# Fetching one step's source rows with SyncE, row by row, in every second round of a GNN max scan

## The edit

In the 14 rounds 3, 5, ..., 29 the gather of step 27 of the round is left out of POOL's work. SP fetches its 128 rows instead: it loads the row numbers, 32 at a time, from a small DRAM table (`sidx_d`, filled once in the head by a DMA of POOL) into 32 registers and issues one DMA of 1 KB for each row, into the buffer `stage`. It does so 11 rows at a time, ahead of each store of a group, over 12 groups, so that in most of the scan SP issues 128 more DMAs in two rounds. ACT's copy of the pair (26, 27) is split in two in these rounds, and its second half reads `stage`. `junk` gives up half its room, and two semaphores alternate between the steps.

```diff
--- before.py
+++ after.py
@@ -55,6 +55,9 @@
 SLOTS = 7
 LEAD = 21
 HOTS = 2 * SLOTS
+BYSP = tuple(range(3, PG - 2, 2))
+SPG, SPK = 3, GO[4] - 1
+SPROWS = 11
 DESCS = 4096
 BD = (1, 3, 4, 6)
 BA = ((0, 2), (5,))
@@ -122,6 +125,7 @@
 
         res_d = nc.dram_tensor("res_d", (NP, C), F32, kind="Internal").ap()
 
+        sidx_d = nc.dram_tensor("sidx_d", (len(BYSP), P), I32, kind="Internal").ap()
         runs = nc.dram_tensor("runs", (N + P * WIN, C), F32, kind="Internal").ap()
         wsp = nc.dram_tensor("wsp", (NE, P, 2 * EW), F32, kind="Internal").ap()
         srcT_d = nc.dram_tensor("srcT_d", (PG, NPE * P), F32, kind="Internal").ap()
@@ -279,13 +283,14 @@
         w1h = plan.at("w1h", [P, KC, C], F32R, high_place(6) + KC * C * 4)
         w1l = plan.at("w1l", [P, KC, C], F32R, high_place(6) + 2 * KC * C * 4)
 
-        p2 = sub(places["free"], ("tab", 4 * (Q + 1) * 4), ("junk", 2 * Q * 2), ("sel", P * 4), ("ids", 2 * NPE * P * 4),
+        p2 = sub(places["free"], ("tab", 4 * (Q + 1) * 4), ("junk", Q * 2), ("stage", C * 4), ("sel", P * 4), ("ids", 2 * NPE * P * 4),
                  ("cnt", 6 * NT * 4), ("zr", P * 2), ("node", NT * 4), ("nodef", NT * 4),
                  ("nodeneg", NT * 4), ("from", NT * 4), ("upto", NT * 4), ("next", 64), ("fixi", 64), ("iof", P * 4), ("ones", P * 4))
         tabh = plan.at("tabh", [P, 4, Q + 1], BF16, p2["tab"])
         tabl = plan.at("tabl", [P, 4, Q + 1], BF16, p2["tab"] + 8 * (Q + 1))
         junk = plan.at("junk", [P, Q], BF16, p2["junk"])
         dig = plan.at("dig", [P, WIN], I32, places["acc"])
+        stage = plan.at("stage", [P, C], F32, p2["stage"])
         sel = plan.at("sel", [P, 2, P], BF16, p2["sel"])
         iof = plan.at("iof", [P, P], F32, p2["iof"])
         w_from = plan.at("w_from", [P, NT], F32, p2["from"])
@@ -319,7 +324,7 @@
         s_zero, s_idn, s_w1s, s_wh, s_wl, s_bb, s_sgn = (sem("s_" + k) for k in "zero idn w1s wh wl bb sgn".split())
         s_mv, s_sd, s_rs, s_h0, s_T, s_hi, s_lo = (sem("s_" + k) for k in "mv sd rs h0 T hi lo".split())
         s_Z, s_z, s_xr, s_store = sem("s_Z"), sem("s_z"), sem("s_xr"), sem("s_store")
-        s_bnd, s_src = sem("s_bnd"), sem("s_src")
+        s_bnd, s_src, s_sidx = sem("s_bnd"), sem("s_src"), sem("s_sidx")
         s_bnv, s_bsd = sem("s_bnv"), sem("s_bsd")
         HEAD_ONLY = s_x + [s_vec, s_w1, s_rg, s_rb, s_zero, s_idn, s_w1s, s_wh, s_wl, s_bb, s_sgn, s_mv, s_sd, s_rs, s_h0, s_T, s_hi, s_lo,
                            s_Z, s_z, s_xr, s_store]
@@ -403,6 +408,9 @@
                 with nc.allow_non_contiguous_dma(reason="127 single elements, once"):
                     pool.dma_start(next_i[0:P - 1, :], bass.AP(io["dst"].tensor, WIN, [[WIN, P - 1], [1, 1]])).then_inc(s_dst, 16)
                 windows(pool, src_i, io["src"], s_src)
+                with nc.allow_non_contiguous_dma(reason="single elements, once"):
+                    pool.dma_start(sidx_d, bass.AP(io["src"].tensor, STEPS * BYSP[0] + SPK, [[2 * STEPS, len(BYSP)], [WIN, P]])
+                                   ).then_inc(s_sidx, 16)
 
                 pool.memset(ones[:], 1.0).then_inc(s_idn, 1)
                 pool.memset(zr[:], 0.0)
@@ -411,6 +419,7 @@
                 pool.wait_ge(s_h0, 1)
                 pool.tensor_tensor(x_all[:, 0:TPC, :], x_all[:, 0:TPC, :], h0c[:], ALU.add).then_inc(s_xr, 1)
                 pool.wait_ge(s_src, 48)
+                pool.wait_ge(s_sidx, 16)
 
             @block.scalar
             def _(act):
@@ -620,6 +629,7 @@
         s_st = [sem(f"s_st{k}") for k in range(NG)]
         s_ids, s_ch, s_cp, s_from, s_sel, s_win, s_half, s_count, s_sums, s_prev, s_ends = (sem("s_" + k) for k in "ids ch cp from sel win half count sums prev ends".split())
         s_accS, s_back = sem("s_accS"), sem("s_back")
+        s_sp = [sem("s_sp0"), sem("s_sp1")]
         s_ohd, s_oha, s_ohf, s_ab, s_pe, s_acc0, s_idp = sem("s_ohd"), sem("s_oha"), sem("s_ohf"), sem("s_ab"), sem("s_pe"), sem("s_acc0"), sem("s_idp")
         s_tt, s_tst, s_tev, s_zh, s_zl, s_srcf, s_srcT, s_srcS, s_srcD = sem("s_tt"), sem("s_tst"), sem("s_tev"), sem("s_zh"), sem("s_zl"), sem("s_srcf"), sem("s_srcT"), sem("s_srcS"), sem("s_srcD")
         s_row, s_c4, s_c5, s_c6, s_c7, s_p2d = (sem(f"s_c{k}_") for k in range(6))
@@ -649,7 +659,11 @@
 
         def by_pool(i, g):
 
-            return GS[g] - (NPE if g == NG - 1 and 1 <= i <= PK else 0)
+            return GS[g] - (NPE if g == NG - 1 and 1 <= i <= PK else 0) - (1 if by_sync(i, g) else 0)
+
+        def by_sync(i, g):
+
+            return g == SPG and i in BYSP
 
         def hot(i, g, v):
 
@@ -718,7 +732,13 @@
                     if J >= 2:
                         i0, p0 = divmod(J - 2, PSLOT // 2)
                         act.wait_ge(s_ch, STEPS * (i0 + 1) + 2 * p0 + 2)
-                    act.activation(ps[:, RAWB[J % 2], :], ring[:, k:k + 2, :].rearrange("p s n -> p (s n)"), ACT.Copy).then_inc(s_cp, 1)
+                    if by_sync(i, SPG) and k + 1 == SPK:
+                        n = BYSP.index(i)
+                        act.activation(ps[:, RAWB[J % 2], 0:C], ring[:, k, :], ACT.Copy)
+                        act.wait_ge(s_sp[n % 2], 16 * P * (n // 2 + 1))
+                        act.activation(ps[:, RAWB[J % 2], C:2 * C], stage[:], ACT.Copy).then_inc(s_cp, 1)
+                    else:
+                        act.activation(ps[:, RAWB[J % 2], :], ring[:, k:k + 2, :].rearrange("p s n -> p (s n)"), ACT.Copy).then_inc(s_cp, 1)
 
                 def high(i):
                     wait(act, s_part, 16 * i + 16)
@@ -808,6 +828,23 @@
                 sp.dma_start(srcT_d.rearrange("g (s w) -> (g s) w", w=P), srcTs[:]).then_inc(s_srcD, 16)
                 sp.wait_ge(s_srcD, 16)
 
+                regs = [sp.alloc_register(f"row{j}") for j in range(32)]
+
+                def sync_rows(i, g):
+
+                    at = NG * i + g
+                    n = (at - (NG * (BYSP[0] - 2) + SPG + 1)) // (2 * NG)
+                    if not 0 <= n < len(BYSP):
+                        return
+                    first = (at - (NG * (BYSP[n] - 2) + SPG + 1)) * SPROWS
+                    if first == 0 and n:
+                        sp.wait_ge(s_cp, pair(BYSP[n - 1], SPK // 2) + 1)
+                    for p in range(first, min(first + SPROWS, P)):
+                        if p % 32 == 0:
+                            sp.load(regs, sidx_d[n:n + 1, p:p + 32])
+                        row = nc.s_assert_within(sp.snap(regs[p % 32]), 0, N - 1)
+                        sp.dma_start(stage[p:p + 1, :], runs[bass.ds(row, 1), :]).then_inc(s_sp[n % 2], 16)
+
                 def columns(i, h):
                     sp.dma_start(ids[:, bass.ds(h, 1), :].rearrange("p a n -> p (a n)"),
                                  srcT_d[bass.ds(i, 1), :].rearrange("a n -> (a n)").partition_broadcast(P)).then_inc(s_ids, 16)
@@ -848,6 +885,7 @@
                     if piece is not None:
                         fetch(i, *piece)
                     for g in range(NG):
+                        sync_rows(i, g)
                         store(i, g)
                         if g == 4 and piece is not None:
                             keep(i, *piece)
```

## What the kernel has to compute

```python
# x: (6250, 256), src and dst: (200000,), dst sorted
h = batch_norm(x @ w1.T + b1, g1, bt1)
diff = h[src] - h[dst]
m = jax.ops.segment_max(diff, dst, num_segments=N)
m = jnp.where(jnp.isfinite(m), m, 0.0)
hg = jax.nn.gelu(batch_norm(jnp.concatenate([h, m], axis=-1) @ wg.T + bg, gg, btg))
out = batch_norm(hg @ w2.T + b2, g2, bt2) + res
...
# then x = x + out, and x = x + ffn(layernorm(x)): 8 experts of three matmuls, weighted
```

## Where the time went without the edit

| | us |
|---|---|
| median of 3 runs | 3028.45 (3028.09 to 3031.5) |
| the profiled execution's own time | 3027.24 |
| its span in the profile | 3025.4 |
| PE busy | 2797.7 (92%) |
| DVE busy | 2292.1 (76%) |
| ACT busy | 1945.7 (64%) |
| POOL busy | 1477.2 (49%) |

### Its profile

The page is one execution under the profiler, slowest core; times in us unless marked ns, Lnnn a source line. Parts: engine busy times, 40 slices in busy tenths (PEclk is TensorE's granted clock), DMA queues, the critical chain, the costliest instruction groups (busy, mean ns, idle before and its releaser), DMA issues. The chain is left out here.

```text
span 3025.4 us, 40431 instructions
## 1 busy us (share of the span) xinstructions
PE 2797.7 (92%) x14193; PEld 2345.9 (78%) x14193; DVE 2292.1 (76%) x4785; ACT 1945.7 (64%) x2677; POOL 1477.2 (49%) x1529
## 2 busy tenths in 40 slices
PE   6688999999999998999999998799799999999998
PEld 5566777777777776777777777688699999999998
DVE  6777888888788787888878775498677677676766
ACT  6467777777777777777777764416466565655554
POOL 1577777777777777777777777641000000000000
PEclk9899999999999999999999999899899999999999
DMA  7567777777777666776666666421324334243231
GB/s 227 173 233 241 242 253 238 245 249 243 248 238 249 226 219 216 235 234 221 227 227 216 223 221 218 164 58 75 105 105 141 114 114 139 105 141 117 105 117 55
DMA packets 165632, 560.92 MB, mean 185 GB/s; under 512 B 31278, under 2 KB 68950, under 8 KB 149428
## 3 DMA queue, kind: packets, MB, share of 16 engines
q1 hardware_dynamic: 88164, 356.25, 32.9%
q0 software_dynamic: 77264, 202.08, 23.1%
HBM read 321.21 MB, written 237.00 MB: 185 GB/s over the span
## 5 line engine op out<-in xcount | busy, mean ns | idle before, releaser
L681 POOL DMA_INDIRECT ring<-runs,src_i x1436 | 1393.0, 970 | 513.7 <-issue 364.8
L1128 PE MATMUL ps<-oh,zhl 128*128 128x512 f32 x3136 | 1289.6, 411 | 122.8 <-ACT oh L709 111.4
L1130 PE MATMUL ps<-oh,zhl 128*128 128x512 f32 x3136 | 1247.5, 398 | 0.0
L886 DVE SCALAR_TENSOR_TENSOR ring<-ring,pen,ps 128x256 f32<-128x256 f32 x1260 | 599.5, 476 | 311.6 <-ACT ps L721 293.3
L1128 PEld LDWEIGHTS ps<-oh,zhl 128*128 128x128 f32 x3136 | 603.9, 193 | 287.8 <-ACT oh L709 133.0
L1130 PEld LDWEIGHTS ps<-oh,zhl 128*128 128x128 f32 x3136 | 603.8, 193 | 119.8
L892 DVE TENSOR_SCALAR oh<-ps,nodef 128x512 fp32r<-128x512 f32 x896 | 668.3, 746 | 0.0
L721 ACT ACTIVATE ps<-ring 128x512 f32<-128x512 f32 x630 | 369.9, 587 | 311.0 <-DMA ring<-runs,src_i 281.5
L703 ACT ACTIVATE oh<-ids,nodeneg 128x512 fp32r<-128x512 f32 x672 | 455.5, 709 | 20.5 <-PE ps L1130 20.5
L1673 ACT ACTIVATE av<-ps,vecs 128x896 f32<-128x896 f32 x224 | 246.4, 1100 | 324.9 <-PE ps L203 324.8
L709 ACT ACTIVATE oh<-oh,ones 128x1024 fp32r<-128x1024 f32 x448 | 414.1, 924 | 1.9
(11 more groups left out here) (291 smaller groups left out, 3964.9 us busy)
## 6 DMA issues: line engine op xcount, KB each, us to landing
runs<-ring SPq DMA_DIRECT2D x170, 768.0 KB, 3.9
fw<-wsp SPq DMA_DIRECT2D x56, 1536.0 KB, 6.5
runs<-ring SPq DMA_DIRECT2D x68, 1024.0 KB, 4.6
ring<-runs,src_i POOLq DMA_INDIRECT x1436, 3.2
ids<-srcT_d SPq DMA_DIRECT2D x32, 256.0 KB, 5.6
res_d<-x_all SPq DMA_DIRECT2D x7, 896.0 KB
y<-res_d SPq DMA_DIRECT2D x7, 896.0 KB, 7.9
part<-in_Wx SPq DMA_DIRECT2D x16, 384.0 KB, 7.3
```

What stands on the lines that cost most here:

```text
L681: pool.indirect_dma_start(ring[:, k, :], None, runs[0:N, :], bass.IndirectOffsetOnAxis(ap=src_i[:, STEPS * i + k:STEPS * i + k + 1], axis= ...
L886: dve.scalar_tensor_tensor(out=ring[:, k, :], in0=ring[:, before, :], scalar=pen[:, STEPS * i + k:STEPS * i + k + 1], in1=row, op0=ALU.add ...
L1128: pe.matmul(ps[:, two + k, :], z_hi(g)[:, v, cols], oh[:, hot(i, g, v), :], start=g == 0 and v == 0, stop=False, skip_group_check=True)
L1130: r = pe.matmul(ps[:, two + k, :], z_lo(g)[:, v, cols], oh[:, hot(i, g, v), :], start=False, stop=False, skip_group_check=True)
```

## Forecast, written ahead of the run

The prediction took POOL's stream of gathers to bound the scan, PE close behind: 3028.4 - 17.6 = 3010.8 us, plus about 1 us for contention, gave 3012 us, range 3006 to 3045 us.

## On the chip

Run time went up by 8.9%.

| | before | changed |
|---|---|---|
| median, us | 3029.3 (8 runs, 3024.51 to 3032.32) | 3299.18 (8 runs, 3293.3 to 3307.66) |
| span in the profile, us | 3025.4 | 3302.5 |
| mean granted TensorE clock | 0.967 | 0.929 |

The changed kernel is slower by 8.9%: the ratio of its time to that of before is 1.0893 (95% interval 1.0877 to 1.0909). The forecast was 3012 us, faster.

A forecast was written before the change was run, and what follows sets the result against it.

The forecast's parts named there:

- the gathers of GpSimd set the pace: In the scan, POOL starts one gather each 1.26 us, 52.8 us a round of 42; taking 14 away saves 17.6 us.
- a row costs SyncE 0.5 us: On SP in the scan: 0.40 us an issue, 0.5 us with register work, so 32 us of each 52.8 us round.
- The way to slower that I had named: SP limits above about 0.77 us a row; at 0.9 us, 61 us a round, near 3250 us; slower had chance 0.27.
- late stores are absorbed by the ring: SP's stores go out up to 5.5 us later; the ring's 25 steps between chain and POOL's refill absorb it.
- the longer head is hidden: In POOL's head, one added DMA of 1792 single elements hides behind the first layer, with nothing charged.
- Contention of the small transfers: Contention was given about 1 us, added back to the sum of 3010.8 us.

## Afterwards

### Why the prediction was wrong

The main cause of the outcome: SyncE's instruction stream was overfilled. Fetching 128 rows with row numbers taken from registers takes it 113 us in two rounds that last 106 us, and it has its stores and prefetches to issue besides. SyncE, which waited for VectorE 1339 us of 1460 us before, hardly waits afterwards (58 us of 1750 us), and two rounds take 121 to 131 us after the first pair. With 1792 transfers of the same size but fixed row numbers, so without loads and arithmetic on SyncE, the kernel took 3025.0 us in place of 3299.2 us.

- **That the gathers of GpSimd set the pace, and leaving out 14 of them is worth 14 x 1.26 = 17.6 us: right.** With these gathers left out and nothing in their place, the kernel took 3013.4 us, 15 us less than before. With the gathers left out and the rows fetched by SyncE from fixed places, and without the table in the head, it took 3010.7 us, 17.3 us less.
- **That a row costs SyncE 0.5 us: wrong, and this is the step that failed.** I took the 0.40 us of an issue seen in the head and added 0.1 us for the register work. The issue of 1 KB is shorter than that, 228 ns in the median, but the arithmetic takes 188 + 37 ns, assertion and move 18 + 29 ns, and the gaps between the instructions some 0.2 us: 0.703 us a row in the median, and 0.760 us in the mean, as some issues take up to 0.96 us. With the registers loaded once and all the arithmetic kept, the kernel took 3115.1 us, 90 us more than with fixed rows.
- **The loads of the registers were left out of the sum.** The diff shows four of them a step, and no row of the trace before had a price for one. Each holds SyncE 3.98 us, 15.9 us in two rounds. Leaving out all but the first four took 184 us off; the 52 loads last 52 x 3.98 = 207 us. The Trainium skill, page "Runtime: NRT & Kernel Launch", section "Instruction fetch mechanics", gives about 200 ns for each register, in bulk too, which for 32 is an estimate of 6.4 us. The trace shows 3984 / 32 = 124 ns a register, which decides here. Whether a load of fewer registers is shorter no run shows, as all 56 are of 32.
- **The costs do not add; they meet a limit.** With the 56 loads kept and only 8 of 128 rows of a step computed, the kernel took 3023.1 us: the loads cost nothing while SyncE had time left. Per row, loads spread over it, the change costs (97.3 + 15.9) / 128 = 0.88 us. The way to slower that I had named said that SyncE becomes the limit above 0.77 us a row, and that 0.9 us would end near 3250 us. That was the right mechanism, but its size was too small: it gave SyncE 3.5 us a round for everything else, and at 0.88 us a row it makes 64 x 0.88 + 3.5 = 59.8 us a round, 7.0 us more in each of 28 rounds, about 3224 us by this estimate and 75 us short. In the trace everything else takes about (129.4 - 113.2) / 2 = 8.1 us a round, waits included, while SyncE also moves the expert weights, and (122 - 113.2) / 2 = 4.4 us later, and the head is longer too. The sum itself went by an estimate 0.38 us a row too low, and its uncertainty, which decided between the two outcomes, was not in the range.
- **That late stores are absorbed by the ring: right for a delay, wrong for a deficit.** With the loads kept and 8 of 128 rows computed, about half of the stores went out without a wait for VectorE, so late (97 of 194), and the kernel took 3023.1 us: such delays cost nothing. A SyncE that falls behind in each group uses up any distance, and then GpSimd waits for stores (79 us between 500 and 1500 us) and ScalarE for a prefetch of expert weights and for stores (181 and 76 us), and behind it VectorE and TensorE. The prefetches, which no distance of the ring protects, were not in the prediction.
- **That the longer head is hidden: wrong, about 13 us.** The DMA of 1792 single elements that builds the table stands beside the loads of the input, which then take 38.09 us to issue in place of 21.12 us; the scan starts 12.7 us later, and leaving this DMA out of the kernel with fixed rows took 14.3 us off. The Trainium skill, page "DMA: Bandwidth & Descriptors", section "Specifications", wants at least 512 bytes for a transfer at line rate. The trace agrees: the element here is 4 bytes, and the DMA of 7 KB took 32.0 us to land, about 0.2 GB/s. By that much the change would have given back most of its gain even with rows for nothing: 3025.0 us against 3010.7 us.
- **Contention of the small transfers: about nothing, as forecast.** With the transfers from fixed rows, and without the table, the kernel took 3010.7 us; with the gathers left out and no transfers in their place it took 3013.4 us. ScalarE did wait for rows in the buffer, 47.5 us in all, but putting the gathers back on GpSimd and leaving the rows of SyncE unread gave 3296.9 us (one execution), so this wait has no part either.

The sum as the traces have it: the head +12.7 us, the scan (from its first cast to the first gather behind it, 1848 us before and 2111 us after) +263 us, the dense stages about +1.5 us, together 277 us between the two spans. Within the scan the gain of some 17 us is gone in SyncE's limit. What the gaps between SyncE's instructions of one row are made of, and why some of its issues last so much longer, was not taken apart, and fewer rows per group, or the table made elsewhere, were not tried.

### What to carry to other kernels

An engine that only issues DMAs has a budget like any other: before work is moved onto it, multiply every instruction of the new stream (loads of registers, arithmetic, checks, issues and the gaps between them) by its count in one period and set it against the period. If a step of the sum rests on a price that no row shows, work out the price at which the sign turns; where that lies near the estimate (0.77 against 0.5 us a row here), the range has to hold both outcomes. A table built in a kernel's head from single elements is not free because its engine is idle: look at whose transfers run beside it.

### What the runs showed of the hardware

- A load of 32 registers of SyncE from DRAM: 3.98 us (median of 56), or 124 ns a register, and SyncE runs nothing else meanwhile.
- A DMA with a computed row costs SyncE 0.703 us from row to row in the median and 0.760 us in the mean, of which the DMA instruction is 0.228 us in the median and at most 0.963 us; with a fixed row some 4.1 us for 11, about 0.4 us each.
- 1792 DMAs of 1 KB on SyncE's queue, beside gathers and stores that keep the DMA engines 0.70 to 0.74 busy, cost the kernel nothing measurable (17.3 us gained with them, 15 us with the gathers alone left out).
- One DMA of 1792 single elements of 4 bytes in DRAM took 32.0 us to land and held back the issue of five 0.9 MB loads beside it by 17 us (10 us in the kernel with fixed rows: 30.96 us in place of 21.12 us).
- The mean granted clock fell from 0.967 to 0.929 with the pauses of TensorE, yet a matmul took 412 ns and 411 ns before: here the clock is a sign of the waits, not a cause.
